# SP reads tile numbers without bounds checks, and loads local ends in one transfer

### What is the reference?

```python
kj = k[src] + e
vj = v[src] + e
logits = jnp.einsum('ehc,ehc->eh', q[dst], kj) / np.sqrt(C)
m = segment_max(logits, dst, num_segments=n)
ex = jnp.exp(logits - m[dst])
denom = segment_sum(ex, dst, num_segments=n)
a = ex / (denom[dst] + 1e-16)
agg = segment_sum(vj * a[:, :, None], dst, num_segments=n)
```

### What does the change do?

The tile number is read by another call, for SP alone and without the checks that it lies in 0 to 391. The two transfers of a group's local ends, each to 64 partitions, become one to 128 partitions, so VectorE waits for 16 instead of 32 counts a group. Order and conditions of the loads and stores stay the same.

```diff
-    def tile_of(self, sp, u, i, p):
+    def tile_of(self, u, i, p):
+
         col = self.column(u, i, p)
         col = slice(col, col + 1) if isinstance(u, int) else ds(col, 1)
-        return sp.value_load(self.k["slots"][0:1, 0, col], min_val=0, max_val=T - 1)
+        return self.nc.values_load_multi_w_load_instructions(
+            self.k["slots"][0:1, 0, col], engines=(mybir.EngineType.SP,), min_val=0, max_val=T - 1,
+            skip_runtime_bounds_check_because="slot_rows counts at most T begins, less one, and not below 0")[1][0]
 
     def rows_of_nodes(self, sp, u, par):
-        for i in range(2):
-            lo = self.column(u, i, 0)
-            rows = self.tables["local"][lo:lo + PAIRS] if isinstance(u, int) else self.tables["local"][ds(lo, PAIRS)]
-            sp.dma_start(self.drow[i * WIN:(i + 1) * WIN, par], rows[None].to_broadcast([WIN, PAIRS, P])
-                         ).then_inc(self.s_dr[par], 16)
+        rows = self.tables["local"][self.columns(u)].rearrange("(i q) e -> i (q e)", i=2)
+        sp.dma_start(self.drow[:, par].rearrange("p q e -> p (q e)"),
+                     rows[:, None].to_broadcast([2, WIN, PAIRS * P])).then_inc(self.s_dr[par], 16)
...
-            t = self.tile_of(sp, u, i, p)
+            t = self.tile_of(u, i, p)
...
-                v.wait_ge(s_dr[par], use * 32)
+                v.wait_ge(s_dr[par], use * 16)
```

More of the change, by code:

```diff
@@ L189, in column, with columns @@
         return u * G + i * PAIRS + p
-    def tile_of(self, sp, u, i, p):
+    def columns(self, u):
+        return slice(u * G, (u + 1) * G) if isinstance(u, int) else ds(u * G, G)
+    def tile_of(self, u, i, p):
         col = self.column(u, i, p)
         col = slice(col, col + 1) if isinstance(u, int) else ds(col, 1)
-        return sp.value_load(self.k["slots"][0:1, 0, col], min_val=0, max_val=T - 1)
+        return self.nc.values_load_multi_w_load_instructions(
+            self.k["slots"][0:1, 0, col], engines=(mybir.EngineType.SP,), min_val=0, max_val=T - 1,
+            skip_runtime_bounds_check_because="slot_rows counts at most T begins, less one, and not below 0")[1][0]
     def rows_of_nodes(self, sp, u, par):
-        for i in range(2):
-            lo = self.column(u, i, 0)
-            rows = self.tables["local"][lo:lo + PAIRS] if isinstance(u, int) else self.tables["local"][ds(lo, PAIRS)]
-            sp.dma_start(self.drow[i * WIN:(i + 1) * WIN, par], rows[None].to_broadcast([WIN, PAIRS, P])
-                         ).then_inc(self.s_dr[par], 16)
+        rows = self.tables["local"][self.columns(u)].rearrange("(i q) e -> i (q e)", i=2)
+        sp.dma_start(self.drow[:, par].rearrange("p q e -> p (q e)"),
+                     rows[:, None].to_broadcast([2, WIN, PAIRS * P])).then_inc(self.s_dr[par], 16)
     def index(self, sp, u, par):
-        col = slice(u * G, (u + 1) * G) if isinstance(u, int) else ds(u * G, G)
-        sp.dma_start(self.si[:, par], self.k["src_col"][:, col]).then_inc(self.s_index[par], 16)
+        sp.dma_start(self.si[:, par], self.k["src_col"][:, self.columns(u)]).then_inc(self.s_index[par], 16)
     def features(self, sp, u, par, p):
         for i in range(2):
-            t = self.tile_of(sp, u, i, p)
+            t = self.tile_of(u, i, p)
             sp.dma_start(self.ft[:, par, i, p],
```

### Where does the old version spend its time?

One profiled execution on the slowest core, in us unless ns is written; L12 is line 12 of the kernel. 1 busy time (PEld: TensorE's weight loads), 2 busy tenths in 40 slices (PEclk: granted clock), 3 DMA queues, 4 the chain that ended last, 5 costly groups with the idle time before them and its releaser, 6 DMA issues. The chain is left out here.

```text
span 2309.1 us, 52666 instructions
## 1 busy us (share of the span) xinstructions
PE 1974.4 (86%) x9157; PEld 1205.0 (52%) x9158; DVE 1647.8 (71%) x2878; ACT 1409.6 (61%) x5010; POOL 1234.7 (53%) x1271
## 2 busy tenths in 40 slices
PE   5889999999999995677999999999999842489886
PEld 2356555555655552333565555555565522456664
DVE  7678888887887885586888888888888728622221
ACT  1238887887888885122688888888788826211111
POOL 4256655655665562364666656666565427055554
PEclk9999999999999997699999999999999955599998
DMA  5668888888888884565888888888888666523332
GB/s 172 171 213 253 254 253 251 251 250 250 257 250 247 256 253 140 184 184 146 257 258 258 251 258 249 250 259 252 244 260 255 212 193 155 168 48 52 54 52 36
DMA packets 346240, 476.53 MB, mean 206 GB/s; under 512 B 66943, under 2 KB 279399, under 8 KB 346186
## 3 DMA queue, kind: packets, MB, share of 16 engines
q0 software_dynamic: 87648, 237.00, 38.1%
q1 hardware_dynamic: 257726, 238.12, 32.7%
q10 hardware_dynamic: 812, 0.83, 0.1%
HBM read 399.50 MB, written 94.38 MB: 214 GB/s over the span
## 5 line engine op out<-in xcount | busy, mean ns | idle before, releaser
L888 POOL DMA_INDIRECT e_work<-kv_table,e_si x880 | 899.9, 1023 | 597.3 <-PE e_ps_s L934 324.8
L907 PE MATMUL e_ps_e<-e_we,e_ft 112*128 112x256 f32 x3520 | 886.3, 395 | 63.3 <-DMA e_ft<-in_ft 37.0
L987 ACT ACTIVATE e_work<-e_work 128x64 f32<-128x64 f32 x3520 | 888.4, 335 | 11.3
L907 PEld LDWEIGHTS e_ps_e<-e_we,e_ft 112*128 112x128 f32 x3520 | 639.2, 191 | 285.6 <-issue 148.0
L1044 DVE TENSOR_TENSOR e_work<-e_work,e_ps_e 128x1024 f32<-128x1024 f32 x440 | 533.9, 1213 | 44.4 <-DMA e_work<-kv_table,e_si 42.9
L1055 DVE TENSOR_TENSOR e_prod<-e_work,e_ps_q 128x512 f32<-128x512 f32 x440 | 297.9, 677 | 95.1 <-issue 93.8
L919 PE MATMUL e_ps_q<-q,e_hotT 64*128 x880 | 306.7, 429 | 15.5 <-issue 13.4
L1005 ACT COPY e_q_odd<-q 64x256 f32 x440 | 176.8, 402 | 220.6 <-issue 190.2
L934 PE MATMUL e_ps_s<-e_work,e_seg 128*64 128x264 f32 x1760 | 300.3, 420 | 11.7 <-issue 11.7
L922 PE MATMUL e_ps_q<-e_q_odd,e_hotT 64*128 64x256 f32 x880 | 306.9, 429 | 0.0
L1062 DVE TENSOR_REDUCE e_lg<-e_prod 128x8 f32<-128x512 f32 x440 | 299.3, 680 | 3.0
(11 more groups left out here) (259 smaller groups left out, 1668.1 us busy)
## 6 DMA issues: line engine op xcount, KB each, us to landing
e_ft<-in_ft SPq DMA_DIRECT2D x880, 112.0 KB
partials<-e_res SPq DMA_DIRECT2D x440, 132.0 KB
e_drow<-local_dst SPq DMA_DIRECT2D x176, 80.0 KB
e_work<-kv_table,e_si POOLq DMA_INDIRECT x880
kv_table<-first_outs SPq DMA_DIRECT2D x25, 256.0 KB
kv_table<-middle_outs SPq DMA_DIRECT2D x25, 256.0 KB
w<-in_w1x SPq DMA_DIRECT2D x8, 512.0 KB, 10.3
w<-in_w2x SPq DMA_DIRECT2D x8, 512.0 KB, 9.6
```

What stands on the lines that cost most here:

```text
L888: nc.gpsimd.indirect_dma_start(work[:, par, i, p, KAT:SLOT], None, tables["kv"], bass.IndirectOffsetOnAxis(si[:, par, g:g + 1], 0), bounds ...
L907: mm = nc.tensor.matmul(ps_e[:, pair_slot(par, p), i], ft[:, par, i, p, c], we[:, c], start=(c == 0), stop=(c == 1))
L987: mul = nc.scalar.activation(row[:, h * HW:h * HW + C], row[:, VAT + h * C:VAT + (h + 1) * C], ACT.Copy, scale=row[:, h * HW + C:(h + 1) * ...
```

### How long did it take before?

| What | Value |
|---|---|
| median of 3 executions | 2314.4 us (2313.34 to 2317.23) |
| the profiled execution: its time, its span | 2311.24 us, 2309.1 us |
| TensorE busy (matmul) | 1974.4 us, 86% |
| VectorE busy | 1647.8 us, 71% |
| ScalarE busy | 1409.6 us, 61% |
| GpSimd busy | 1234.7 us, 53% |
| mean DMA rate | 206 GB/s |
| `e_ft` loads issued by SP | 880, 112.0 KB each |
| `partials` stores issued by SP | 440, 132.0 KB each |
| `e_drow` (local ends) loads issued by SP | 176, 80.0 KB each |

### What did the forecast say?

SP's instruction stream was taken to bound the edge groups; with 2 to 4 us saved there, TensorE would bound them. Regaining 0.5 us in each of 88 groups gives 2314 - 44 = 2270 us, range 2250 to 2302 us.

### Faster or slower?

Run time went up by 2.4%.

The changed kernel takes 2370.5 us (median of 4, 2365.1 to 2376.8) against 2314.7 us before: ratio 1.0239, 95% interval [1.0215, 1.0263]. It is 56 us slower, where 2270 us had been forecast.

A forecast was written before the change was run, and what follows sets the result against it.

The forecast's parts named there:

- SP's own instruction stream bounds the group: In the two edge passes, 88 groups of ten slots, SP's issuing fills the 17.28 us from one index load to the next.
- A check costs 0.15 to 0.35 us: In SP's feature transfers: removing ten checks a group saves SP 1.5 to 3.5 us.
- The single transfer saves SP about 0.6 us: In SP's stream: dropping one of two transfers of local ends saves about 0.6 us a group.
- Local ends and features land earlier, and both waits shrink: In the edge passes: TensorE's 15.4 us wait for features and VectorE's 41.9 us for local ends, in 600 us, both shrink.
- TensorE bounds the group then, and 0.5 us of a group or 44 us come back: In each edge group: of 0.8 to 0.9 us beyond TensorE's busy time, 0.5 returns, over 88 groups 44 us.
- The way to the other side: gathers late because features burst, 2327 us: In the edge passes: tighter feature transfers delay gathers 0.15 us a group, giving 2327 us; chance of slower 0.04.
- Less of a gain, if a denser TensorE is granted a lower clock: On TensorE: a lower granted clock reduces the gain; no size given, called likelier than the slowdown to 2327 us.

### Why was the prediction wrong?

**The main cause of the outcome.** The kernel became 56 us slower because the single transfer of local ends runs on 2 of the 16 DMA engines, which delays GpSimd's gathers. With the single transfer alone, the checks kept, the kernel took 2368.6 us, 2.1% more than before; with the checks removed alone 2256.7 us, 2.7% less than before and 114 us less than the changed kernel. With everything as in the changed kernel but the outermost dimension of that transfer's source 4, 8 or 128 (flat) instead of 2, it took 2291.5, 2259.9 and 2267.2 us, ratios of 0.9882, 0.9754 and 0.9772 to the kernel before instead of 1.0239 (these three load other local ends into part of the partitions, with the same bytes). That the number of engines follows that dimension is read from the packets of 4 bytes, with which engines report that they are done: they grow by 88 for each engine, one a group. It is also read from the reports themselves: of a single transfer one comes 1.0 us after the issue and two after 7.4 us and more; with 4 and 8 as outermost dimension 4 and 8 come late, and with the flat source there are 16. The Trainium skill has the rule (DMA: Bandwidth & Descriptors, Why a DMA increments its semaphore by 16 and not by 1): the number of engines is the largest up to 16 that divides the slowest dimension of both sides. In the same page's Rules for kernel authors it adds that an outermost dimension c below 16 confines the whole transfer to at most c engines. The packets agree: 30 fewer a group in the changed kernel, 16 for the transfer saved and 14 for the engines not used.

**How two engines slow a group.** A backlog builds up in each group and goes away again. The single transfer had landed 7.8 us after its issue (median); before, both transfers had landed 4.3 to 4.7 us after the issue of the first one. The gathers for a join that were issued in the 6 us after it took 7.1 us to land, 4.6 in the kernel before; those issued 12 us after it or later took 4.2 us, 4.9 before. Every gather is carried by all 16 engines (16 reports). Among the delayed ones the last two reports trailed the others by 1.2 us, 0.2 before: these fit the two engines that also carry the local ends. But the other reports were late as well, 5.7 us after the issue instead of 4.4, and no run shows how the two engines hold up the rest. VectorE's joins, which need the gathered rows, waited 68.5 us for them in 600 us instead of 10.7. The gathers can't be issued much earlier, as GpSimd waits for the sums that free their buffers (188.2 us in 600); the features are loaded a group ahead, and no wait for them is left.

The mean load of the two engines comes near the time without settling it. A group moves 4.32 MB (252 GB/s x 17.14 us, the mean of 35 groups in 600 us), 0.16 MB of it local ends, so each engine has 260 KB of other work a group. On 16 engines the local ends add 10 KB to each, on two 80 KB. An engine moves 18.8 GB/s while it works (265 GB/s at a busy share of 0.88 in the kernel with only the checks removed), so by this estimate the two need 18.1 us a group. The changed kernel took 17.56 us a group ((885.46 - 253.31) us over 36 groups), the kernel before 17.19 ((862.04 - 260.32) / 35) and the one with only the checks removed 16.33 ((829.90 - 258.36) / 35). So the estimate is 3% too high for two engines, and with four it gives 16.0 us where 16.8 were taken. That the two engines are not busy throughout is seen from the gathers issued late in a group: they land in 4.2 us, and their last two reports trail the others by 0.3 us only.

**The steps of the prediction.**
- *SP's own instruction stream bounds the group.* Right: with its checks removed, and nothing else, the kernel went from 2319.7 to 2256.7 us, and the group from 17.19 to 16.33 us.
- *A check costs 0.15 to 0.35 us.* Right: the step from one feature transfer to the next went from 1.17 to 0.90 us, 0.27 us for each check. The readings behind it were a little off: ten transfers in 10.84 us are 1.17 us apart, not 1.08, as the run holds nine steps and one transfer's own time, and the stores 0.57 us, not 0.55.
- *The single transfer saves SP about 0.6 us.* **This is the step that failed**, in what it saves and in what it costs. With it alone SP's time from the issue of the local ends to the first feature transfer went from 2.01 to 1.91 us: 0.1 us saved, as the gap behind the transfer grew from 0.85 to 1.25 us. The price in the DMA engines stood at nothing without a reason: the prediction took one transfer for half the cost of two of the same bytes and never asked over how many engines the new shape spreads. With the single transfer alone the kernel was 2.1% slower.
- *Local ends and features land earlier, and both waits shrink.* The waits did, from 41.9 to 4.3 us and from 15.4 to none, as SP issues the loads earlier. But the local ends take 7.8 us to land where they took 4.3 to 4.7.
- *TensorE bounds the group then, and 0.5 us of a group or 44 us come back.* With only the checks removed this holds, and the size was low: 63 us. The prediction had left 0.3 us a group for hand-overs at its end, and TensorE was busy for 1090.07 of 1100 us once SP kept ahead. In the changed kernel it doesn't hold: TensorE waits for the joins and these for the gathers.
- *The way to the other side: gathers late because features burst, 2327 us.* The symptom was the right one, its cause not: with the burst and two transfers the kernel is fast, with the single transfer and no burst it is slow.
- *Less of a gain, if a denser TensorE is granted a lower clock.* It was not: the granted clock of the kernel with only the checks removed was 0.930 to 0.933 in its runs, against 0.930 to 0.935 before.

### What carries over to other kernels?

When two transfers are merged into one, read the outermost dimension of both sides of the new one: here a source of 2 x 64 x 640 put 160 KB on two engines. That made the kernel 56 us slower than before and hid the 63 us that the other half of the change was worth, though almost nothing waited for the transfer itself (4.3 us in 600). The wait showed up at the gathers, which share the engines and have little slack, so look for a victim beside the changed line, and count the small packets on the page: here a drop of 30 for one transfer saved, more than its own 16, told that the other had lost engines. And where the issuing engine's timeline has no gap, the price of an instruction on it is real time: ten checks of 0.27 us a group were worth 2.7% of the whole kernel. The same timeline shows that the length of an issue is not its whole price: read the start of the next instruction too.

### What was not expected of the hardware?

Already 4 engines instead of 16 for 3.7% of the bytes (0.16 of 4.32 MB) cost over 1% of the time (2291.5 us, ratio 0.9882, against 0.9754 and 0.9772 with 8 and 16 engines), while 8 cost nothing that could be seen. The shares of a gather on the other 14 engines came late too when two engines were loaded (5.7 us instead of 4.4), which is open. One flat transfer of 160 KB was 10 us slower than two of 80 KB (2267.2 against 2256.7 us, in the same session, ratios 0.9772 and 0.9734 with intervals that just don't touch), though SP spends less on it (0.99 instead of 1.72 us up to the first feature transfer); 8 blocks at 0.9754 can't be told from either. And the issue of the transfer on 2 engines leaves SP a longer gap behind it than one on 16: with checks 1.25 us instead of 0.85, without them 0.98 instead of 0.57; on 4 and 8 engines it was 0.98 too.
